# Causal masking of exponentials by GpSimd instead of by matmuls, and projections at regular places

**Profile.** One profiled execution on the slowest core, in us unless ns is written; L12 is line 12 of the kernel. 1 busy time (PEld: TensorE's weight loads), 2 busy tenths in 40 slices (PEclk: granted clock), 3 DMA queues, 4 the chain that ended last, 5 costly groups with the idle time before them and its releaser, 6 DMA issues.

```text
span 500.8 us, 8266 instructions
## 1 busy us (share of the span) xinstructions
PE 397.4 (79%) x2964; PEld 215.7 (43%) x2964; DVE 300.1 (60%) x779; ACT 165.0 (33%) x387; POOL 167.9 (34%) x155
## 2 busy tenths in 40 slices
PE   2749555797793989388989899789978899988867
PEld 2548222454342434234744345437434445643324
DVE  6874989665753595047475676453555564467455
ACT  3325300231342425223152524142424453332500
POOL 6311614303622164203628184521011101293640
PEclk9956958757987899769999999899998999999789
DMA  8458892279329933998186878893997591474721
GB/s 267 156 164 194 296 383 78 80 118 286 98 82 163 273 77 85 160 295 219 51 190 165 245 192 188 216 274 106 139 239 182 154 157 17 127 243 115 243 84 44
DMA packets 57352, 85.72 MB, mean 171 GB/s; under 512 B 3840, under 2 KB 44640, under 8 KB 55776
## 3 DMA queue, kind: packets, MB, share of 16 engines
q1 hardware_dynamic: 49040, 71.24, 55.7%
q10 hardware_dynamic: 5200, 9.77, 5.3%
q0 software_dynamic: 3072, 4.20, 5.1%
HBM read 62.84 MB, written 22.15 MB: 170 GB/s over the span
## 4 chain that ended last, share of the span: by engine, by line
PE 49%; DVE 26%; DMA 10%; POOL 4%; issue 4%; SPq 3%; ACT 2%; ACTq 1%; DVEq 0%; POOLq 0%
PE ring L1137 7%; PE ring L1061 6%; PE pmax L939 6%; PE pv L975 6%; PE psc L955 5%; DVE mx L833 4%; PE ring L1042 4%; DMA k<-parts_d 4%; PE ring L1104 4%; DVE wdn L788 4%; PE ring L1122 2%; DMA parts_d<-parts 2%; PE pmax L941 2%; DVE rots L818 2%; DMA acc<-in_L_attn_x 2%
## 5 line engine op out<-in xcount | busy, mean ns | idle before, releaser
L833 DVE TENSOR_REDUCE mx<-pmax 128x1 f32<-128x384 f32 (+3 forms) x176 | 108.4, 640 | 71.4 <-PE pmax L941 68.7
L677 ACT ACTIVATE probs<-psc 128x512 f32<-128x512 f32 (+1 forms) x176 | 93.9, 558 | 111.5 <-PE psc L957 108.8
L939 PE MATMUL pmax<-k,q 96*128 96x128 bf16 (+3 forms) x256 | 74.0, 327 | 45.0 <-DVE mx L833 23.7
L955 PE MATMUL psc<-q,k 99*128 99x512 bf16 (+3 forms) x256 | 69.8, 317 | 8.7 <-ACT probs L677 6.7
L939 PEld LDWEIGHTS pmax<-k,q 96*128 96x128 bf16 x256 | 26.4, 104 | 90.1 <-DVE mx L833 39.1
L542 POOL DMA_INDIRECT exp_mem<-xn_rows,toku x16 | 16.0, 1000 | 114.1 <-ACT exp_mem L683 82.1
L588 POOL DMA_INDIRECT y_planes<-exp_mem,sctu x16 | 25.6, 1598 | 84.0 <-ACT exp_mem L704 50.7
L941 PE MATMUL pmax<-cstb,identb 128*128 128x128 bf16 x256 | 53.6, 236 | 0.0
L975 PE MATMUL pv<-probs,att_mem 128*32 128x128 f32 (+3 forms) x512 | 51.8, 479 | 0.0
L957 PE MATMUL psc<-cstb,identb 128*128 128x128 bf16 x256 | 51.5, 228 | 0.0
L955 PEld LDWEIGHTS psc<-q,k 99*128 99x128 bf16 x256 | 25.7, 102 | 40.6 <-ACT probs L677 21.2
(11 more groups left out here) (163 smaller groups left out, 598.0 us busy)
## 6 DMA issues: line engine op xcount, KB each, us to landing
wgu_mem<-in_L_ffn_w_gate SPq DMA_DIRECT2D x16, 704.0 KB, 10.0
wgu_mem<-in_L_ffn_w_up SPq DMA_DIRECT2D x16, 704.0 KB, 12.4
wdn<-in_L_ffn_w_down SPq DMA_DIRECT2D x16, 704.0 KB
y_planes<-den ACTq DMA_DIRECT2D x4, 2304.0 KB, 17.7
parts_d<-parts SPq DMA_DIRECT2D x48, 128.0 KB
q<-parts_d SPq DMA_DIRECT2D x48, 128.0 KB, 5.3
wdn<-y_planes SPq DMA_DIRECT2D x8, 512.0 KB, 4.4
wgu_mem<-y_planes SPq DMA_DIRECT2D x8, 512.0 KB, 6.3
```

The lines of the kernel that those rows point to most:

```text
L677: nc.scalar.activation(probs[:, o:o + n * w], psc[(NF * g + i) % 2][:, 0:n * w], ACT.Exp, scale=DK ** -0.5).then_inc(exp_done, 1)
L833: nc.vector.tensor_reduce(mx[:, qc, h0:h0 + n], r, AX.X, ALU.max).then_inc(max_emptied, 1)
L939: nc.tensor.matmul(o, q6[0:KQ, u % 2, h, P * qc:P * qc + P], k6[0:KQ, u % 2, h, 0:w], start=True, stop=False)
L955: nc.tensor.matmul(o, k6[0:KM, u % 2, h, P * kc:P * kc + P], q6[0:KM, u % 2, h, P * kc:S], start=True, stop=False)
```

**Starting point.**

| | before |
|---|---|
| device time, median of 3 runs | 499.62 us (498.3 to 503.43) |
| the profiled execution | 502.75 us, span 500.8 us |
| granted TensorE clock, mean | 0.891 of 2.4 GHz |
| TensorE busy | 397.4 us (79%), 2964 matmuls |
| VectorE busy | 300.1 us (60%) |
| ScalarE busy | 165.0 us (33%) |
| GpSimd busy | 167.9 us (34%), 155 instructions |
| TensorE in 140 to 163 us | 14.10 of 23 us, clock 0.80 |
| TensorE in 188 to 214 us | 17.09 of 26 us, clock 0.86 |
| TensorE in 260 to 300 us | 35.01 of 40 us, clock 1.00 |
| TensorE in 345 to 370 us | 22.24 of 25 us, clock 1.00 |
| TensorE in 370 to 432 us | 55.74 of 62 us, clock 0.97 |
| VectorE in 370 to 432 us | 34.16 of 62 us |
| GpSimd in 432 to 470 us, in 470 to 501 us | 22.38 of 38, 9.88 of 31 us |

**Computes.**

```python
xn = layernorm(x)
# attention: 16 heads of 16, rotary embedding on q and k
q, k, v = heads(xn @ wq.T), heads(xn @ wk.T), heads(xn @ wv.T)
q, k = rope(q), rope(k)
attn = einsum('bhqd,bhkd->bhqk', q, k) / sqrt(16)
attn = where(tril, attn, -inf)
out_a = einsum('bhqk,bhkd->bhqd', softmax(attn), v) @ wo.T
# experts: 64, top 6 kept from a softmax over all, at most 32 tokens each
y = combine(topk_w, (silu(buf @ w_gate) * (buf @ w_up)) @ w_down)
shared = (silu(xn @ sw_gate) * (xn @ sw_up)) @ sw_down
return x + out_a + y + shared
```

**Patch.** The projections of block u and the store of its parts get places of a regular pattern; the store is a step of its own ("parts") in the queue of SyncE. The mask matmul of the second scoring pass and its constant go; instead GpSimd sets to zero, by an `affine_select` per key chunk over four heads (128 x 4 x 128 f32), the exponentials above the diagonal, at places 9, 13, 15 and 19 of the stage that computes them, and TensorE waits for that select before it multiplies the values. The mask matmul of the first pass stays.

```diff
--- before.py
+++ after.py
@@ -50,8 +50,8 @@
 ROWS = P + T + P
 
 
-C_ID, C_COS, C_SIN, C_OWN, C_HALF, C_ROW, C_PERM, C_TRI, C_M1, C_M2, C_IDS, C_END = (
-    0, 128, 640, 1152, 1156, 1158, 1160, 1288, 1416, 1544, 1672, 1704)
+C_ID, C_COS, C_SIN, C_OWN, C_HALF, C_ROW, C_PERM, C_TRI, C_M1, C_IDS, C_END = (
+    0, 128, 640, 1152, 1156, 1158, 1160, 1288, 1416, 1544, 1576)
 
 
 def score_fills():
@@ -72,6 +72,7 @@
 
 MAX_E = [0, 0, 2, 4, 5, 6, 8, 9, 10, 12, 13]
 EXP_E = [4, 5, 6, 8, 8, 9, 11, 12, 14, 15, 15]
+CUT_E = [9, 13, 15, 19]
 VAL_E = [3] * 4 + [7] * 4 + [11] * 4 + [14] * 4
 
 
@@ -93,7 +94,7 @@
 
 START = [
     ('ln', 0), ('wT', 0), ('wT', 1), ('wT', 2), ('wT', 3), ('wT', 4), ('xT', 2), ('ln', 1), ('xT', 0),
-    ('xT', 1), ('xT', 3), ('proj', (0, 0)), ('proj', (0, 1)), ('ln', 2), ('xT', 4), ('lg', 0), ('xT', 5),
+    ('xT', 1), ('xT', 3), ('proj', (0, 0)), ('proj', (0, 1)), ('parts', 0), ('ln', 2), ('xT', 4), ('lg', 0), ('xT', 5),
     ('lg', 3), ('lg', 1), ('xT', 7), ('xT', 6), ('lg', 2), ('ln', 3), ('lg', 4), ('xT', 8), ('xT', 9),
     ('lg', 5), ('xT', 10), ('lg', 6), ('xT', 11), ('lg', 7), ('xT', 12), ('lg', 8), ('xT', 13), ('lg', 9),
     ('xT', 14), ('lg', 10), ('xT', 15), ('lg', 11), ('lg', 12), ('lg', 13), ('lg', 14), ('lg', 15),
@@ -101,9 +102,8 @@
     ('sh', (0, 0, 1)), ('pos', 0), ('pos', 1),
 ]
 
-QK_AT = [
-    (1, 18), (3, 2), (5, 2), (7, 0), (9, 0), (11, 3), (13, 6),
-]
+QK_AT = [(2 * u - 1, 0) for u in range(1, NU)]
+PARTS_AT = [(0, 19)] + [(2 * u - 2, 17) for u in range(2, NU)]
 
 
 def at(n):
@@ -134,10 +134,7 @@
     (17, 0),
 ]
 
-PROJ_AT = [
-    (0, 15), (0, 17), (2, 6), (2, 11), (4, 13), (4, 15), (6, 15), (6, 16), (7, 16), (7, 17), (8, 16),
-    (8, 17), (9, 13), (9, 16),
-]
+PROJ_AT = [(0, 8), (0, 13)] + [(2 * u - 2, e) for u in range(2, NU) for e in (3, 7)]
 
 FIN_AT = [
     (6, 17), (6, 19), (6, 19), (7, 1), (10, 16), (10, 16), (10, 19), (11, 0), (14, 18), (14, 18), (14, 19),
@@ -161,6 +158,7 @@
     put("zero", [(0, 2), (0, 6), (0, 10), (0, 14)])
     put("planes", PLANES_AT)
     put("tree", TREE_AT)
+    put("parts", PARTS_AT, range(1, NU))
     put("qk", QK_AT, range(1, NU))
     for u, positions in enumerate(NORM_AT):
         put("norm", positions, [(u, q) for q in range(NORMS[u])])
@@ -172,6 +170,7 @@
     put("V", V_AT, [(b, i) for b in range(1, B) for i in range(2)])
     put("proj", PROJ_AT, [(u, i) for u in range(1, NU) for i in range(2)])
     put("hot", ONEHOT_AT)
+    put("cut", [(g + 1, e) for g in range(NA) for e in CUT_E], [(g, kc) for g in range(NA) for kc in range(CB)])
     put("sh", SHARED_AT, [(b, m, i) for b in range(B) for m in range(3) for i in range(2)][2:])
     put("fin", FIN_AT)
     for s in range(NA + 2):
@@ -371,7 +370,7 @@
         qk_in = [sem(f"qk_in{i}") for i in range(2)]
         max_full = sem("max_full"); max_emptied = sem("max_emptied"); mp_ready = sem("mp_ready")
         m_in = [sem(f"m_in{i}") for i in range(2)]
-        sc_full = sem("sc_full"); exp_done = sem("exp_done")
+        sc_full = sem("sc_full"); exp_done = sem("exp_done"); cut_done = sem("cut_done")
         pv_done = sem("pv_done"); den_ready = sem("den_ready"); norm_done = sem("norm_done")
         gb_in = [sem(f"gb_in{i}") for i in range(NGB)]
         tree_done = sem("tree_done"); gb_used = sem("gb_used"); acc_done = sem("acc_done"); out_done = sem("out_done")
@@ -397,8 +396,7 @@
         ident = cst[:, C_ID:C_ID + P]
         tri = cstb[:, 0:P]
         mask_qk = cstb[:, P:2 * P]
-        mask_kq = cstb[:, 2 * P:3 * P]
-        ids = cstb[:, 3 * P:3 * P + 2 * NC].rearrange("p (c t) -> p c t", t=2)
+        ids = cstb[:, 2 * P:2 * P + 2 * NC].rearrange("p (c t) -> p c t", t=2)
         cosT = cst[:, C_COS:C_COS + S]
         low, high = cst[:, C_HALF:C_HALF + 1], cst[:, C_HALF + 1:C_HALF + 2]
         sinT = cst[:, C_SIN:C_SIN + S]
@@ -480,9 +478,7 @@
                 elif kind == "slots":
                     load_experts(0)
                     load_experts(1)
-                elif kind == "proj" and a[1] == 1:
-
-                    a = a[0]
+                elif kind == "parts":
                     buf = a % 2
                     sp.wait_ge(parts_ready, split_count(a))
                     if a >= 2:
@@ -566,6 +562,14 @@
                     idb = ids.rearrange("p c (o t) -> p c o t", o=1).broadcast_to([P, NC, NG, 2])
                     pool.wait_ge(const_b, 2)
                     nc.gpsimd.tensor_copy(disp[:, :, :, 0:2], idb).then_inc(weights_ready, 1)
+                elif kind == "cut":
+
+                    g, kc = a
+                    w = S - P * kc
+                    pool.wait_ge(exp_done, NF * g + max(i for i in range(NF) if SECOND[i][0] == kc) + 1)
+                    block = probs[:, PT_OFF[kc]:PT_OFF[kc] + 4 * w].rearrange("p (h w) -> p h w", h=4)[:, :, 0:P]
+                    nc.gpsimd.affine_select(block, block, [[0, 4], [1, P]], ALU.is_ge, 0.0, base=0,
+                                            channel_multiplier=-1).then_inc(cut_done, 1)
                 elif kind == "disp":
                     pool.wait_ge(tok_ready, 1)
                     pool.wait_ge(onehot_used, 4)
@@ -952,9 +956,8 @@
                 for j in range(n):
                     h = 2 * (h0 + j) + hg
                     o = psc[f % 2][:, w * j:w * j + w]
-                    nc.tensor.matmul(o, k6[0:KM, u % 2, h, P * kc:P * kc + P], q6[0:KM, u % 2, h, P * kc:S],
-                                     start=True, stop=False)
-                    last = nc.tensor.matmul(o[:, 0:P], identb[:, :], mask_kq, start=False, stop=True)
+                    last = nc.tensor.matmul(o, k6[0:KM, u % 2, h, P * kc:P * kc + P],
+                                            q6[0:KM, u % 2, h, P * kc:S], start=True, stop=True)
                 last.then_inc(sc_full, 1)
 
             def values_begin(g):
@@ -971,6 +974,7 @@
                 w = S - P * kc
                 if j == 0:
                     pe.wait_ge(exp_done, NF * g + max(i for i in range(NF) if SECOND[i][0] == kc) + 1)
+                    pe.wait_ge(cut_done, CB * g + kc + 1)
                 o = PT_OFF[kc] + w * j
                 last = nc.tensor.matmul(pv[hg][32 * j:32 * j + 32, P * kc:S],
                                         vhat[:, kc, HB * (u % 2) + 2 * j + hg, :], probs[:, o:o + w],
@@ -1158,7 +1162,6 @@
     c[p, C_PERM + p % EG * CAP + p // EG] = 1
     c[:, C_TRI:C_TRI + P] = p[:, None] < p[None, :]
     c[:, C_M1:C_M1 + P] = np.where(p[None, :] > p[:, None], f(-1e30), f(0))
-    c[:, C_M2:C_M2 + P] = np.where(p[:, None] > p[None, :], f(-1e30), f(0))
     c[:, C_IDS:C_IDS + 2 * NC:2] = np.arange(NC)[None, :] + 1
     c[:, C_IDS + 1:C_IDS + 2 * NC:2] = p[:, None]
     return c
```

**Predicted.** TensorE was taken to set the pace in steady stages, VectorE's maxima second, with early waits for keys. 499.6 - 10 (mask matmuls) - 11 (keys' waits) + 2 (selects at the end) = about 481 us, range 471 to 494 us.

**After the run.** Run time went up by 1.9%.

| | before | after |
|---|---|---|
| first measurement, median (lowest to highest, runs) | 501.52 us (498.3 to 508.67, 4) | 510.27 us (507.16 to 512.74, 4) |
| the ratio of it | | 1.019, interval 1.0132 to 1.0249 |
| measured again beside the experiments | 499.78 us (496.95 to 506.26, 7) | 511.75 us (508.69 to 514.32, 4) |
| the ratio of it | | 1.0265, interval 1.0177 to 1.0353 |
| the profiled execution | 502.75 us, span 500.8 us | 507.16 us, span 505.4 us |

What follows compares the result with a forecast made beforehand.

Steps and rivals of the forecast that it cites:

- the two gains: On TensorE: 10 us from removing the second pass's mask matmuls and 11 us from shorter waits for keys.
- 256 mask matmuls at 0.06 us, 10 us of them gained: Second scoring pass: removal frees about 15 us of TensorE time; 10 us counted, since waits for maxima stay.
- The keys' waits, 11 us gained: TensorE's waits for the next head block's keys, 17.0 us, shrink to a few us through earlier projections; 11 us gained.
- Later blocks' projections move later, with room to spare: Projections of blocks after those used from stages 4 and 6 move later with room to spare; no cost was charged.
- The 2 us at the end: GpSimd's selects stand among the trees of the expert combination at the end; 2 us charged.
- Nothing for VectorE: The 64 selects moved onto GpSimd were charged no cost on VectorE.
- GpSimd's busy time: 64 selects of 128x512 f32 add 45 to 85 us on GpSimd, an engine busy 168 of 501 us.
- The strongest way to a slower kernel: Selects of 3 us or more queue on GpSimd, stalling 2 us in 16 stages, gains halved: about 520 us; slower 0.07.

**Why the prediction was wrong.**

It forecast 481 us (471 to 494); the kernel took 510.27 us, 1.019 of before, and 1.0265 in a second measurement. **The main cause is that neither of the two gains came.** The new places, charged with 11 us gained, gave none as a whole: alone, with the mask matmuls kept and no selects, the kernel took 501.4 us (ratio 1.0055, interval 1.0019 to 1.0091). Selects in place of the mask matmuls, charged with 8 us gained together, cost some 7 to 10 us on top of that.

How much of the 7 to 10 us belongs to the selects and how much to the missing matmuls depends on which is changed first.

| from the new places alone, 1.0055 | first step | second step, to the changed kernel |
|---|---|---|
| selects first | selects added: 1.0304 (1.0239 to 1.0369), +12 us | matmuls removed: 514.49 to 511.75 us, -2.7 us, intervals overlap |
| matmuls first | matmuls removed: 1.0171 (1.0101 to 1.0242), +6 to +7 us | selects added: 508.12 to 510.27 or 511.75 us, +2 to +4 us, intervals overlap |

In neither order do the removed matmuls give the 10 us of the forecast. The 2 us for the selects are far too little in one order and about right in the other.

**256 mask matmuls at 0.06 us, 10 us of them gained: wrong.** At full clock and with TensorE setting the pace the gain exists: stage 14 is 22.6 us long in the kernels with these matmuls and 22.0 us in those without, at clock 1.00. That is 0.6 us a stage and would be 9.6 us in 16 stages. Over the whole, removing them gave 2.7 us with selects present, within the intervals, and without selects it made the kernel slower. What took it back, as far as the runs show it, is the granted clock. TensorE was busy at the 1.2 GHz level for 79 us before, 87 us with the new places alone and 89 us with selects and mask matmuls both; without the mask matmuls it was 107 us, with no selects, and 106 and 108 us in the two profiles of the changed kernel. By estimate, 18 us more at half speed are about 9 us lost. The profiled runs with the matmuls have mean clocks of 0.891 to 0.905, those without (one of them has the last 32 of 256) 0.870 to 0.877. Over all runs the ranges meet: the kernel with the last 32 ran at 0.855 to 0.900. A stall shows how waits and the clock meet. At the end of stage 12, at 388 us, the changed kernel:

```profile
388.63 0.59 PE L1093 MATMUL ring<-identb,mp 128*12 128x128 bf16 x4 [2.47 <-DVE mp L848]
389.14 3.29 PE L1065 MATMUL ring<-xnT,swg 128*128 128x512 f32 x4
```

and the kernel with the same places, mask matmuls and no selects:

```profile
389.44 0.38 PE L1093 MATMUL ring<-identb,mp 128*12 128x128 bf16 x4 [0.41 <-DVE mp L848]
389.76 1.99 PE L1065 MATMUL ring<-xnT,swg 128*128 128x512 f32 x4
```

After 2.47 us of waiting for VectorE's split of the row maxima the same four matmuls take 3.29 us instead of 1.99. The Trainium skill, "TensorE: Matmul & The Clock Gate", section "What's actually happening", puts it as "the default state is throttled, and activity releases the throttle"; less activity with a lower clock is what these runs show. The pair without selects shows that it is not the selects alone (clock 0.885 to 0.909 with the matmuls, 0.862 to 0.874 without); how much of it is the matmuls and how much the waits in each stretch stays open.

**The keys' waits, 11 us gained: right in mechanism, smaller than thought, and then lost.** The two waits of 15.7 us in front of stages 4 and 6 shrank to one of 2.6 us, and stage 6 began 7.2 us earlier in the changed kernel (205.3 against 212.5 us). With only blocks 1 to 3 moved, mask matmuls kept and no selects, the kernel took 493.98 us, ratio 0.9852 (0.9757 to 0.9947), 7 us gained. The rest was the cover of another wait: without selects TensorE now waited 7 to 9 us for the row maxima on their way into `q6`, the tile of the queries, which had travelled while it stood waiting for the keys (0.5 us before).

**"Later blocks' projections move later, with room to spare": wrong.** Those of blocks 5 to 7 do move later, but block 4's move earlier, from places 15 and 16 of stage 6 to places 3 and 7. Stage 6 is 33.8 us long with them there and 29.4 us with them at 15 and 16. Three VectorE operations of 0.7 us for each projection stand in front of maxima for which TensorE waits: 3.9 us against 1.3 in this stage, at a clock of 0.90 against 0.94. With blocks 4 to 7 moved as well as 1 to 3, the ratio is 1.0055 instead of 0.9852, some 10 us. Only these 4.4 us are located. The other 5 to 6 us lie, in the two profiles, in stages whose lists are the same in both kernels and whose clock differs, so that they may be no effect of the places; their cause was not found.

**The 2 us at the end: right in kind, mis-sized.** The stretch from stage 15 on is 60.5 us before, 61.8 us with the new places alone, 61.1 us with the mask matmuls gone as well, and 61.6 us with the last two groups masked by matmul. With selects in it, it is 65.9 us in the changed kernel, 67.0 us with the mask matmuls put back, and 67.0 us with the selects at the old places. So it is 4 to 6 us. GpSimd walks its list in order: a select that waits for its exponentials holds the additions of the expert combination behind it.

```profile
442.70 0.72 POOL L600 TENSOR_TENSOR wdn<-wdn 128x256 f32<-128x256 f32 x1
448.12 0.64 POOL L571 TENSOR_SCALAR_AFFINE_SELECT probs<-probs 128x512 f32<-128x512 f32 x1 [4.69 <-ACT probs L681]
448.72 1.27 POOL L599 TENSOR_TENSOR wgu_mem<-wgu_mem 128x512 f32<-128x512 f32 x1
```

This is GpSimd's timeline in the changed kernel: 4.69 us idle in front of the select, with additions behind it. The kernel before had no such gap there; its additions followed each other from 438.8 us on. In the kernels without selects in the last stretch GpSimd's last addition ended 42.2 to 42.8 us after stage 15 began, in the changed kernel 47.4 us after. VectorE's last additions wait for it. Its waits for GpSimd in this stretch are no longer in total (9.5 us, and 10.4 us with the new places alone), so it is the last one that counts.

**"Nothing for VectorE": wrong.** GpSimd's busy time was forecast well (46.9 us for 64 selects; 45 to 85 forecast, and the two durations it names give 43 to 81). But VectorE's operations with SBUF operands become long while GpSimd works. In the changed kernel the cast of 128x16 in the split of the row maxima took 174 ns where no GpSimd work overlapped it and 875 ns on average where a select did; the addition of two 128x256 tiles in SBUF took 421 and 754 ns. The maxima read from PSUM did not change (691 and 686 ns at 512 columns), nor did the sum of an SBUF and a PSUM tile (421 and 422 ns). The Trainium skill, "GPSIMD Engine Reference", section "1. Specifications", says that the SBUF interfaces are shared with VectorE, with contention for instructions in a 2-port mode or with two SBUF inputs; the trace agrees for the two-input operations, 421 against 754 ns, and for those with a PSUM input, unchanged. The cast has one input, and no run shows its mode.

The split is short, but it ends the stage: the maxima must be transposed, copied and sent into `q6` before the next stage's place 4. The selects at places 15 and 19 fall on it. From the last maximum to the end of the split took 34.8 us in all 16 stages of the changed kernel and 26.9 us without its selects; with the mask matmuls kept it took 34.0 and 26.8 us. It took 27.8 us with the selects at the old places, where the cost of replacing matmuls by selects was only 4 us (503.78 us, ratio 1.0082); why fewer selects fell on it there was not tried. TensorE's own waits for the split were 12.4 us in the changed kernel, 5.5 us with the new places alone and 3.5 us before. These are not all lost time: the 8 us appear in the split whether the mask matmuls are there or not, while the selects cost 12 us in one case and 2 to 4 in the other. Why the two differ stays open.

**The strongest way to a slower kernel** named a select of 3 us or more that stalls the values. Selects took 0.8 us on average, one 3.39 us, and no wait of TensorE for a select stands in the profile. The forecast of this way, about 520 us, came near the measured time, but by luck: only GpSimd's order at the end worked as it said.

**What to carry to other kernels.**

Work moved to an idle GpSimd can be paid for on VectorE, where an operation with SBUF operands runs beside it; before moving it, look for VectorE's short operations on the path and give the moved work places away from them, and behind no instruction that must wait. A wait that a change removes is worth only what is left when the waits it covered are counted; read what was in flight meanwhile. TensorE work removed in stages where TensorE also waits can come back as a lower clock, so take the gain from stages at full clock and expect less elsewhere. And when a change of several parts is taken apart, add the parts in more than one order: here one order puts 12 us on the selects, the other 2 to 4.

**What the runs showed of the hardware that was not expected.**

- VectorE and GpSimd hold each other up, by up to seven times on short operations: the 128x16 cast took 174 ns alone and up to 1252 ns beside selects. A select took 0.63 us in most cases, and 3.39 us beside a run of VectorE operations on 128x256 bf16 tiles in SBUF (3.4 to 3.8 us there in every profile with selects). In the changed kernel, GpSimd's line and VectorE's:

```profile
95.71 3.39 POOL L571 TENSOR_SCALAR_AFFINE_SELECT probs<-probs 128x512 f32<-128x512 f32 x1 [11.77 <-ACT probs L681]
```

```profile
94.32 4.29 DVE L792 TENSOR_SCALAR wdn<-wgu_mem 128x256 bf16<-128x256 bf16 x31
```

- 256 matmuls of 128 columns more cost 2.7 us in one pair of kernels, within the intervals, and made another pair faster (508.12 to 501.4 us), with the clock higher in both.
- Times of one kernel spread with the granted clock of the run: the changed kernel 507.16 us at 0.877 and 512.74 us at 0.866.
